# One-hot tables with the tiles innermost, left splits beside the experts, and attention outputs in halves

**Profile.** How to read it: one execution, slowest core, us unless ns; L and a number is a source line. 1 busy time by engine, 2 the same in 40 slices (tenths; PEclk the granted TensorE clock), 3 DMA queues, 4 the chain that set the end, 5 groups by cost and what they waited for, 6 DMA issues and landing times.

```text
span 264.0 us, 5027 instructions
## 1 busy us (share of the span) xinstructions
PE 224.5 (85%) x1673; PEld 124.6 (47%) x1673; DVE 192.2 (73%) x447; ACT 196.8 (75%) x372; POOL 187.1 (71%) x190
## 2 busy tenths in 40 slices
PE   0795487959999999999798798989897699999984
PEld 0482236949999999998122122221222132232312
DVE  2977962785866686764779877787979897877653
ACT  2568626435667676768999899989997899999971
POOL 9170058646898876698599999999689999998000
PEclk9999866898999999999999999999999999999999
DMA  6994001341214535744461028410482001010011
GB/s 204 455 438 209 1 22 40 86 165 40 66 59 125 139 86 148 221 95 128 108 195 34 20 76 231 133 29 21 122 238 72 20 1 43 1 40 4 0 40 46
DMA packets 18045, 27.73 MB, mean 105 GB/s; under 512 B 3024, under 2 KB 15216, under 8 KB 17632
## 3 DMA queue, kind: packets, MB, share of 16 engines
q1 hardware_dynamic: 15408, 22.47, 25.9%
q0 software_dynamic: 2272, 4.66, 7.0%
q10 hardware_dynamic: 336, 0.25, 0.4%
HBM read 13.27 MB, written 4.65 MB: 68 GB/s over the span
## 4 chain that ended last, share of the span: by engine, by line
PE 53%; DVE 17%; ACT 16%; issue 10%; DMA 2%; DVEq 0%; SPq 0%
PE ps L657 12%; PE ps L646 12%; ACT shared L933 12%; PE ps L725 9%; PE ps L710 6%; DVE ps L1198 4%; PE ps L737 3%; PE ps L566 2%; DMA x_sb<-x_tiles 2%; PE ps L584 1%; PE ps L635 1%; PE ps L687 1%; PE ps L585 1%; DVE shared L1083 1%; DVE parts L1145 1%
## 5 line engine op out<-in xcount | busy, mean ns | idle before, releaser
L933 ACT ACTIVATE shared<-ps 128x1024 f32<-128x1024 f32 x128 | 120.8, 1035 | 10.2 <-DVE ps L1198 8.6
L1198 DVE TENSOR_TENSOR ps<-ps,mend_sb 128x256 f32<-128x256 f32 (+1 forms) x128 | 69.7, 561 | 23.3 <-PE ps L710 22.8
L349 POOL DMA_INDIRECT shared<-xn_scr,source_i x39 | 47.3, 1213 | 35.3 <-DVE source_i L1068 14.8
L725 PE MATMUL ps<-shared,v_sb 128*9 128x512 f32 x512 | 66.9, 594 | 1.8 <-DVE out_heads L1205 1.0
L897 ACT ACTIVATE shared<-ps,shared 128x128 f32<-128x128 f32 x156 | 44.6, 369 | 26.0 <-PE ps L646 24.2
L710 PE MATMUL ps<-stacked 64*128 64x512 bf16 x256 | 47.6, 385 | 11.0 <-ACT shared L933 9.2
L1083 DVE COPY shared<-panels 128x1156 f32 x39 | 38.1, 978 | 16.0 <-DVE y_rows L1120 12.2
L710 PEld LDWEIGHTS ps<-stacked 64*128 64x128 bf16 x256 | 12.2, 92 | 77.2 <-ACT shared L933 69.2
L646 PE MATMUL ps<-shared 128*128 128x128 f32 x312 | 44.0, 287 | 2.9 <-ACT shared L904 2.9
L657 PE MATMUL ps<-shared 128*128 128x128 f32 x312 | 42.7, 281 | 0.0
L646 PEld LDWEIGHTS ps<-shared 128*128 128x128 f32 x312 | 40.5, 203 | 3.6 <-ACT shared L904 3.4
(11 more groups left out here) (163 smaller groups left out, 244.3 us busy)
## 6 DMA issues: line engine op xcount, KB each, us to landing
stacked<-parts SPq DMA_DIRECT2D x72, 128.0 KB, 2.5
panels<-weights SPq DMA_DIRECT2D x1, 4624.0 KB, 18.8
y_scr<-y_rows SPq DMA_DIRECT2D x19, 128.0 KB
x_sb<-x_tiles SPq DMA_DIRECT2D x4, 256.0 KB, 4.7
xn_scr<-x_sb SPq DMA_DIRECT2D x1, 1024.0 KB, 9.9
xnT<-x_tiles SPq DMA_DIRECT2D x1, 1024.0 KB, 5.2
fold_sb<-fold SPq DMA_DIRECT2D x1, 768.0 KB, 7.3
out<-panels SPq DMA_DIRECT2D x3, 256.0 KB, 2.1
```

Of the source, the lines that this page charges most:

```text
L349: nc.gpsimd.indirect_dma_start(x_rows[:, i % X_SLOTS, :], None, xn_scr, bass.IndirectOffsetOnAxis(ap=source_i[:, i:i + 1], axis=0)).then_i ...
L725: last = nc.tensor.matmul(ps[32 * g:32 * g + VW, OUT_BANK, :], v_sb[:, b * QT + tile, h, :], probs_fast[:, duo % DUO_SLOTS, g // 2, g % 2, :],
L933: nc.scalar.activation(probs_fast[:, duo % DUO_SLOTS, couple, :, :], ps[:, score_bank(n):score_bank(n) + 2, :], ACT.Exp).then_inc(fast_pro ...
L1198: nc.vector.tensor_tensor(both, both, mend_sb[:, mends].unsqueeze(1).to_broadcast([P, 2, mends.stop - mends.start]), ALU.mult).then_inc(fa ...
```

**Timings so far.**

| what | value |
| --- | --- |
| median of 3 runs | 265.06 us (264.96 to 266.7) |
| profiled execution, its own time | 265.81 us |
| span of the profiled execution | 264.0 us |
| busy: TensorE | 224.5 us (85%) |
| busy: VectorE | 192.2 us (73%) |
| busy: ScalarE | 196.8 us (75%) |
| busy: GpSimd | 187.1 us (71%) |
| granted TensorE clock, 23 to 34 us | 0.87 |
| granted TensorE clock, 34 to 47 us | 0.63 |
| granted TensorE clock, 47 to 60 us | 0.89 |
| granted TensorE clock, 90 us to 261 us | 1.00 |

**Task.**

```python
xn = layernorm(x)
# attention
q = xn @ Wq
latent = (xn @ Wk + xn @ Wv) @ W_down_kv
k, v = latent @ W_up_k, latent @ W_up_v          # 16 heads of 8
scores = einsum('bhqd,bhkd->bhqk', q, k) * scale
scores = scores * exp(-1e-4 * |i - j|)           # and clips at +-10000
attn = (softmax(scores) @ v) @ Wo
# experts
logits = xn @ Wr.T + br
w = softmax(top_k(logits, 2))
for e in range(8):
    y = gelu(xn @ W1[e].T + b1[e]) @ W2[e].T + b2[e]
    ffn = ffn + weight_of(e)[:, None] * y        # zero where e was not chosen
out = x + attn + layernorm(ffn + xn) * ln_w + ln_b
```

**Modification.** The one-hot tables are laid out with the slot's tile index innermost; the comparison tables (`lanes_b`, `starts_b`) come ready in bf16 by a DMA of their own (`hot`) and lie in a part of `parts` that is used later. The ScalarE product on `tile_hot` is placed one batch earlier, one pair of squares later. The first maxima of the norms come before the expert loop, the check and the flag two tiles later. All four left splits are placed in the expert loop, each over seven tiles. In attention the outputs and the turns are made in halves of the queries, in a table of units.

```diff
-OUTPUTS_AFTER, HEADS_AFTER, TURN_AFTER, NORMAL_AFTER = 4, 11, 13, 15
+HEADS_AFTER, TURN_AFTER, NORMAL_AFTER = 12, 14, 16
+OUTPUTS_AT = (5, 6, 7, 7, 8, 9, 10, 11)
...
+        hot_b = parts[:, 1].rearrange("p k a s -> p (k a s)")[:, 0:HOT_WIDE]
+        lanes_b = hot_b[:, 0:P * HOT].rearrange("p (l n) -> p l n", n=HOT)
+        starts_b = hot_b[:, P * HOT:HOT_WIDE].rearrange("p (j n) -> p j n", n=TOP * TILES)
...
-        lane_hot = places[:, 0:TOP * TILES * P].rearrange("p (n l) -> p n l", l=P)
-        tile_hot = places[:, TOP * TILES * P:TOP * TILES * (P + 3 * WORK)].rearrange("p (n a j) -> p n a j", a=3, j=WORK)
+        lane_hot = places[:, 0:TOP * TILES * P].rearrange("p (c l n) -> p c l n", l=P, n=HOT)
+        tile_hot = places[:, TOP * TILES * P:TOP * TILES * (P + 3 * WORK)].rearrange("p (a j n) -> p a j n", a=3, j=WORK)
...
-        LEFT_SPLIT_AT = {2: (8, 16, 24, 32, 40), 3: (48, 56, 64, 70, 78)}
-        PROJECT_AT = [TURN_AFTER + 2 * GROUP * group + 4 for group in PROJECT_GROUPS]
+        PROJECT_AT = [NORMAL_AFTER + 2 * GROUP * group + 1 for group in PROJECT_GROUPS]
-        MULTIPLY_AT = [n + 2 for n in PROJECT_AT]
+        MULTIPLY_AT = [n + 3 for n in PROJECT_AT]
-        NORMS_AT, VERDICT_AT, CHECK_AT, FLAG_AT = 3, 5, 6, 8
-        LEFT_AT = (21, 27)
+        NORMS_AT, VERDICT_AT, CHECK_AT, FLAG_AT = 3, 6, 8, 10
+        LEFT_AT = (10, 17, 24, 31)
+        LEFT_STEPS = (0, 1, 3, 4, 6)
...
             sp.dma_start(mend_sb[:], mend).then_inc(fold_in, 16)
+            sp.dma_start(hot_sb, hot).then_inc(hot_in, 16)
             sp.dma_start(panels[:], weights).then_inc(weights_in, 16)
...
-                last = nc.tensor.matmul(ps[:, 1, 0:2 * WORK], lane_hot[:, n, :], tile_hot[:, n, 1:3, :].rearrange("p a j -> p (a j)"),
+                last = nc.tensor.matmul(ps[:, 1, 0:2 * WORK], lane_hot[:, n // HOT, :, n % HOT],
+                                        tile_hot[:, 1:3, :, n].rearrange("p a j -> p (a j)"),
...
-                def outputs(duo):
+                def outputs(duo, half):
+                    queries = slice(half * HALF, (half + 1) * HALF)
...
-                        last = nc.tensor.matmul(ps[32 * g:32 * g + VW, OUT_BANK, :], v_sb[:, b * QT + tile, h, :],
-                                                probs_fast[:, duo % DUO_SLOTS, g // 2, g % 2, :],
-                                                start=tile == 0, stop=tile == QT - 1, skip_group_check=True)
-                    last.then_inc(fast_used, 1)
+                        last = nc.tensor.matmul(ps[32 * g:32 * g + VW, OUT_BANK, queries], v_sb[:, b * QT + tile, h, :],
+                                                probs_fast[:, duo % DUO_SLOTS, g // 2, g % 2, queries],
+                                                start=tile == 0 and half == 0, stop=tile == QT - 1, skip_group_check=True)
+                    if half:
+                        last.then_inc(fast_used, 1)
...
-                    duo, odd = divmod(n - OUTPUTS_AFTER, 2)
-                    if 0 <= duo < DUOS and not odd:
-                        outputs(duo)
+                    for piece, after in enumerate(OUTPUTS_AT):
+                        group, at = divmod(n - after, 2 * GROUP)
+                        if 0 <= group < GROUPS and at == 0:
+                            outputs(QT * group + piece // 2, piece % 2)
                     group, at = divmod(n - TURN_AFTER, 2 * GROUP)
-                    if 0 <= group < GROUPS - 1 and at == 0:
-                        turn(group)
+                    if 0 <= group < GROUPS - 1 and at < 2:
+                        turn(group, at)
...
-                if b == B - 1:
+                if b == 2:
                     act.wait_ge(tiles_hot, 1)
-                    nc.scalar.mul(tile_hot[:, :, 1, :], tile_hot[:, :, 0, :], place).then_inc(tiles_scaled, 1)
+                    nc.scalar.mul(tile_hot[:, 1, :, :], tile_hot[:, 0, :, :], place).then_inc(tiles_scaled, 1)
                 keep_rows(b)
-                square_rows(b)
+                if b < B - 1:
+                    square_rows(b)
...
             keep_tokens(0)
+            square_rows(B - 1)
             widened(0)
...
+            then(nc.vector.tensor_tensor(tile_hot[:, 0, :, :], wide(parts_b[:, 1, :]), starts_b, ALU.is_equal), tiles_hot)
+            nc.vector.tensor_tensor(tile_hot[:, 2, :, :], tile_hot[:, 0, :, :], wide(tile_of_b[:]), ALU.mult).then_inc(tiles_hot, 1)
             for n in range(0, TOP * TILES, HOT):
-                nc.vector.tensor_tensor(lane_hot[:, n:n + HOT, :], parts_b[:, 0, n:n + HOT].unsqueeze(2).to_broadcast([P, HOT, P]),
-                                        counting_b[:].unsqueeze(1).to_broadcast([P, HOT, P]), ALU.is_equal).then_inc(lanes_hot, 1)
+                nc.vector.tensor_tensor(lane_hot[:, n // HOT, :, :], parts_b[:, 0, n:n + HOT].unsqueeze(1).to_broadcast([P, P, HOT]),
+                                        lanes_b, ALU.is_equal).then_inc(lanes_hot, 1)
...
+            norm_maxima(0)
             for n in range(WORK):
-                if n == NORMS_AT - 1:
-                    norm_maxima(0)
...
-                    if start <= n < start + 5:
-                        split_left(b, n - start)
+                    if n - start in LEFT_STEPS:
+                        split_left(b, LEFT_STEPS.index(n - start))
...
-                    for b, units in LEFT_SPLIT_AT.items():
-                        if n in units:
-                            split_left(b, units.index(n))
```

More of the change, by code:

```diff
@@ L64 @@
 HOT = 8
+HOT_WIDE = P * HOT + WORK * TOP * TILES
 UNIT = 2 * S
@@ L73 @@
 for _name, _wide in (("wq", D), ("wo", D), ("b_router", EXPERTS), ("ln_w", D), ("ln_b", D), ("below", P),
-                     ("counting", P), ("place", 1), ("earlier", EXPERTS * EXPERTS), ("tile_of", TOP * TILES), ("starts", WORK),
+                     ("place", 1), ("earlier", EXPERTS * EXPERTS), ("tile_of", TOP * TILES), ("starts", WORK),
                      ("head_ones", NORM_ROWS), ("ranking", EXPERTS)):
@@ L77, with build @@
     REST_WIDE += _wide
-def build(nc, x_tiles, chain, w_up, w_router, rest, weights, decay, fold, mend, out):
+def build(nc, x_tiles, chain, w_up, w_router, rest, hot, weights, decay, fold, mend, out):
     with ExitStack() as ctx:
@@ L93, in build @@
         rest_sb = sb("rest_sb", [P, REST_WIDE])
-        wq_cols, wo_sb, b_router, ln_w, ln_b, below, counting, place, earlier, tile_of, starts, head_ones, ranking = (
+        wq_cols, wo_sb, b_router, ln_w, ln_b, below, place, earlier, tile_of, starts, head_ones, ranking = (
             rest_sb[:, a:z] for a, z in REST.values())
@@ L141, in build @@
         parts_b = sb("parts_b", [P, 2, TOP * TILES], bf16)
-        counting_b = sb("counting_b", [P, P], bf16)
-        starts_b = sb("starts_b", [P, WORK], bf16)
         tile_of_b = sb("tile_of_b", [P, TOP * TILES], bf16)
@@ L166, in build @@
         parts = sb("parts", [P, 2, 3, PARTS, S], bf16)
+        hot_b = parts[:, 1].rearrange("p k a s -> p (k a s)")[:, 0:HOT_WIDE]
+        hot_sb = hot_b.bitcast(fp32)
+        lanes_b = hot_b[:, 0:P * HOT].rearrange("p (l n) -> p l n", n=HOT)
+        starts_b = hot_b[:, P * HOT:HOT_WIDE].rearrange("p (j n) -> p j n", n=TOP * TILES)
         inv_fast = sb("inv_fast", [P, QT, GROUP, 1])
@@ L204, in build @@
         x_in = [sem(f"x_in{b}") for b in range(B)]
+        hot_in = sem("hot_in")
         chain_in, rest_in, fold_in, weights_in, decay_in = (
@@ L296, in _ @@
             nc.gpsimd.tensor_copy(ones_b[:], head_ones).then_inc(casts_ready, 1)
-            nc.gpsimd.tensor_copy(counting_b[:], counting).then_inc(casts_ready, 1)
             nc.gpsimd.tensor_copy(tile_of_b[:], tile_of).then_inc(casts_ready, 1)
-            nc.gpsimd.tensor_copy(starts_b[:], starts).then_inc(casts_ready, 1)
             pool.wait_ge(xn_ready, TILES // 2)
@@ L490, in _ @@
                         stack_rows(0, kind)
-                for b, tile in enumerate(LEFT_AT):
-                    if pair == (tile + 5) // 2:
+                for b, tile in enumerate(LEFT_AT[:2]):
+                    if pair == (tile + 8) // 2:
                         sp.wait_ge(rows_clear, b + 1)
@@ L510, in _ @@
                     stack_rows(b, KEYS)
-                    if b >= len(LEFT_AT):
+                    if b >= 2:
                         stack_rows(b, LEFT)
@@ L676, in _, with turn_attention @@
                     nc.tensor.transpose(ps[0:1, 2, P:P + NORM_ROWS], verdict[0:NORM_ROWS, 1:2], ident[0:NORM_ROWS, 0:NORM_ROWS]).then_inc(checks_psum, 1)
-            def turn_attention(b):
-                for t in range(QT):
+            def turn_attention(b, tiles=range(QT)):
+                for t in tiles:
                     last = nc.tensor.transpose(ps[:, TURN_BANK, t * P:(t + 1) * P],
                                                attn[:, b * QT + t, :, :].rearrange("p h d -> p (h d)"), ident)
-                last.then_inc(attnT_psum, 1)
+                if QT - 1 in tiles:
```

(56 more changed lines are left out.)

**After the run.** The edit cost 0.94% of the run time.

The changed kernel takes 268.15 us (median of 26 runs, 265.16 to 270.74) against 265.06 us for the kernel before. The ratio is 1.0094, with a 95% interval of 1.0069 to 1.012: 0.9% slower; it compares the fast executions of each kernel alone, while the medians count all 26. The forecast was 256 us, outside its range on the wrong side. The profiled execution took 268.32 us with a span of 266.5 us (before: 265.81 and 264.0 us).

A forecast was written before the change was run, and what follows sets the result against it. The prediction took one-hot tables ahead of the expert loop, the norms' check stopping TensorE, and attention's ScalarE waits as the bounds; 3 + 2 + 5 - 1 = 9 us gave 256 us, between 251 and 261.5 us.

The forecast's parts named there:

- forecast of 9 us: Whole kernel: 3 us from tables, 2 from the norms' check, 5 from attention, less 1 lost elsewhere.
- attention's term: Attention: 5 us of ScalarE's 8.6 us wait for VectorE's mending come back, and 1 us is lost elsewhere.
- the reading of ScalarE's waits: Attention: scores queue behind full output sets; halving shortens that queue by about 0.5 us, bringing back 5 of 8.6 us.
- The 8.6 us: Attention: the part of ScalarE's 10.2 us idle time that waits for VectorE's mending.
- about 0.1 us for each of 64 sets, on a TensorE that is nearly full: Attention: each half pays its start again on TensorE, set against the gain from halved outputs.
- 1 us for all losses: The sum's deduction, worded as 1 us lost elsewhere, beside 5 us regained in attention.
- The rival that was named: Shorter matmuls cost TensorE 0.2 us or more each half, tables read slowly: attention +10 us or more, 270 us; slower: 0.05.
- The one-hot tables: 3 us forecast: Stage before the expert loop: VectorE's tables take 4 us in place of 7.55, so the loop starts 3 us earlier.
- the products on TensorE being unchanged: One-hot stage: TensorE's 32 products, 2.24 us before, were assumed to stay as they were.
- The check of the norms: 2 us forecast: Check stopping TensorE for 3.04 us: maxima move ahead of the loop, check two tiles later, 2 us less.
- The left splits in the expert loop: no cost forecast: Expert loop: added left splits cost VectorE about 6 us, taken up by its idle third.
- Its idle third takes up: Expert loop: VectorE's idle third takes up the about 6 us of added left splits.

**Why the prediction was wrong.**

**The main cause.** Attention's outputs were cut into halves of the queries, and three of every four pairs of halves were spread, one half a unit, between the scores. That alone cost about 8.5 us: with both halves of each set put back to back, every matmul kept, the kernel took 259.63 us in place of 268.15 us. Without the cut at all it took 259.18 us. The kernel before took 265.06 us, so the rest of the change was a gain of 5.4 to 5.9 us that the spread halves more than used up. Of the forecast of 9 us, attention's term was 5 us gained and 1 us lost; measured, attention grew from 131.0 to 135.4 us.

**Mechanism, in TensorE's queue.** What counts is how long a piece holds the queue, from its start to the start of the next. A set of outputs at full width leaves the queue after 0.98 us, a half that stands alone after 0.55 us, two halves back to back after 0.98 to 0.99 us. So the shorter matmuls cost nothing by themselves. The cost is 0.12 us for each additional change between outputs and scores. For one group of eight units the queue holds:

| TensorE, one group | whole sets | halves, one a unit |
| --- | --- | --- |
| scores, 8 x 0.32 us | 2.56 us | 2.56 us |
| outputs | 4 x 0.98 = 3.92 us | 6 x 0.55 + 0.98 = 4.28 us |
| turn | 0.59 us | 2 x 0.37 = 0.74 us |
| sum | 7.07 us | 7.58 us |
| measured pitch | 7.5 us | 7.95 us |

ScalarE needs 8 x 0.94 = 7.5 us. Whole sets fit below it with 0.4 us to spare. Spread halves do not, and one wait of TensorE comes on top in each group: in the unit without a half two score pairs follow each other, and the second has to wait until the exponential three units back has freed its place. The two hold the queue 1.00 us there (171.83 to 172.83 us) in place of 0.64. The chain of work in the changed kernel shows this one detour over VectorE and ScalarE (start us, us, what):

```profile
170.52 0.71 DVE ps L1216
...
171.26 1.03 ACT shared L952
```

The second score pair starts at 172.34 us. Together that is the measured pitch, and TensorE became the bound, where ScalarE had been.

This pitch makes 3.1 us of the loss, in nine of the sixteen groups, and 2.4 us more went in the three groups in which TensorE also projects a batch (0.8 to 0.9 us each). Another 2.7 us lie in one group, and not in the queue's length: an operation of VectorE for the token statistics, 128x4, took 1.25 us beside work of GpSimd where it took 0.17 us with the halves in pairs. Mending came late, ScalarE waited 1.14 us, TensorE stood idle 1.77 us from 196.3 us on, and then its granted clock was 0.64 from 199 to 203 us (0.54 from 200 to 202 us, near the lower of its two levels), so that a half took 0.97 us where it takes 0.55. The other kernel with spread halves, which differs in the lane tables alone, shows the same meeting (1.24 us) and the same fall (0.59 from 199 to 203 us); the clock stayed at 1.00 there in the kernel before and in the three variants without spread halves. That spread halves bring the two operations together is a matter of timing in these two schedules; no run separates it from the halves themselves.

**The step that failed first** is the reading of ScalarE's waits: "a score that queues behind a full set of outputs comes too late", from which 5 of 8.6 us were to come back. In the trace of before ScalarE ran 16 units on end in 15.03 us, 0.94 us each, with full sets in front of the scores:

```profile
158.49 15.03 ACT L933 ACTIVATE shared<-ps 128x1024 f32<-128x1024 f32 x16 [0.72 <-issue]
174.40 14.03 ACT L933 ACTIVATE shared<-ps 128x1024 f32<-128x1024 f32 x15 [0.89 <-DVE ps L1198]
```

Where nothing else disturbed it, the scores came in time, and there was nothing for halves to win, though a half did shorten what a score queues behind, by 0.43 us (0.98 to 0.55), near the 0.5 us of the forecast. The 8.6 us lie in the units with a left split, with a projection, or with the token statistics. With whole sets kept and the splits put out of attention, ScalarE ran 64 units on end at the same 0.94 us, its wait for mending fell to 4.4 us, and attention was 4.7 us shorter (130.9 to 126.2 us, the splits' place as the only difference). That is nearly the whole of the 5 us that were forecast there, from a cause that the prediction named only beside the queue.

**The second failure** is a cost that was named and then not weighed against the slack. The prediction put the start of each half at "about 0.1 us for each of 64 sets, on a TensorE that is nearly full", 6.4 us of TensorE's time; measured it is 0.12 us for three sets in four, 5.8 us. The size was right. But the sum of 9 us took 1 us for all losses, without weighing these 6.4 us against the 0.4 us a group by which TensorE's queue was shorter than ScalarE's. The rival that was named, 270 us from shorter matmuls that cost TensorE 0.2 us or more each half while the strided tables read slowly, had the right sign and the right engine. Its time was within 2 us, in part by luck: a half costs 0.06 us more and only when it stands alone, and the 9.2 us by which attention exceeded that with whole sets include 2.4 us in the group of the meeting with GpSimd (11.13 against 8.77 us).

**The one-hot tables: 3 us forecast, 0.7 us measured.** VectorE's comparisons and its product took 4.1 us in place of 7.55 (0.81 + 0.81 + 2.49), as estimated. The step that failed is "the products on TensorE being unchanged": they went from 2.24 to 4.51 us, since each now reads both operands in steps of 16 and 64 bytes. The granted clock does not explain it: 15 of them filled the stretch from 29 to 31 us at a clock of 1.00, 0.13 us each, while before they took 0.07 us each with the clock near half (0.54 from 31 to 33 us, 0.50 from 33 to 35 us). With the lane tables back to unit steps, eight products took 0.91 us, against 0.52 us before and 1.06 us changed: the moving side carries most of it. The Trainium skill, SBUF — State Buffer, Door 1: The DMA port swizzle, has a note on this: SBUF is read in lines of 16 bytes, and each access that crosses to a new line pays a penalty. Both operands' steps reach a new line with every element, and the traces agree in direction; the note gives no size. For the comparisons, the Trainium skill, Advanced Engine Details and Errata, VectorE Performance Modes, states that 16-bit operands with a unit step in the innermost dimension run at two elements a cycle. The traces agree: 1.22 us before and 0.68 us after for each 128x1024 comparison, a little more than half.

**The check of the norms: 2 us forecast, about 5 measured.** The mechanism was right and the size too small. With tables and check alone changed, that kernel took 259.54 us, 5.5 us less than the kernel before, of which 0.7 us are the tables'. In the two profiled executions the first exponential started at 118.39 us against 124.96 us, 6.6 us earlier. About 1.2 us of this is the clock and no merit of the change: from 44 to 48 us it was at 0.73 and then 1.00 where the kernel before had 0.50, but the whole change, with the same tables and check, had 0.50 there too in its profiled execution, and fell from 0.2 to 1.5 us behind between its first and its third bias. The stall of 3.04 us was gone, and with it its after-effect: in the kernel before the granted clock was 0.76 from 60 to 64 us, and the tile behind the stall took 3.1 us (59.50 to 62.60 us) in place of 1.9; with the check moved the clock was 1.00 there.

**The left splits in the expert loop: no cost forecast, about 3.7 us measured.** "Its idle third takes up" the 6 us was wrong. The idle share of VectorE is an average, and the last of the moved splits comes where GpSimd splits the next batch. Casts of 0.41 us became 1.49 and 1.79 us, VectorE was late with the biases, and TensorE, which bounds that loop, waited. With the splits moved the first exponential started at 122.98 us in place of 118.39 us; 0.9 us of this lay ahead of the first split. What attention gained by the move (4.7 us) the expert loop mostly lost: the kernel took 259.18 us with the splits moved and 259.54 us without.

What stays open: why the groups with a projection lose more than the others, 0.8 to 0.9 us each; whether the late operation beside GpSimd and the fallen clock follow from the spread halves; and how the slow operations beside GpSimd and the wait for a write (1.44 us for `y_scr` at 107.25 us) share the 3.7 us of the splits.

**What to carry to other kernels.**

Before splitting a piece of work on an in-order engine to let others through sooner, add up one period of its queue by the distances between starts and hold it against the engine that leads: here 7.07 against 7.5 us had no room for three more changes between outputs and scores, a turn in two parts and one wait. Look for the longest run in which the leading engine never waits; if it exists with the present order (here 16 units at 0.94 us), look for the causes of the waits elsewhere in what is different there. And when a table's layout is turned to suit its writer, cost its reader too: of 3.4 us won on VectorE, 2.3 us were lost again on TensorE.

**What the runs showed of the hardware that was not expected.**

- Four fp32 output matmuls of 256 columns, one for each head of a set, followed by four more of the same kind, take the time of four of 512 columns (0.98 to 0.99 us). With other work behind each half they take 0.55 us a half. The additional change between kinds of matmul, not the shorter width, costs about 0.12 us.
- A bf16 product of 128x78 took 0.07 us at near half the granted clock with unit steps, and 0.13 us at full clock with steps of 16 and 64 bytes.
- A cast of 128x512 on VectorE took 0.41 us alone and up to 1.79 us beside elementwise work of GpSimd; an operation of 128x4 took 0.17 us alone and 1.25 us when one of GpSimd of 1.28 us had started 0.07 us before it.
